# Attention block on a Trainium2 core: both products of an output projection issued ahead of the fourth score

**Profiler page.** The page is one execution under the profiler, slowest core; times in us unless marked ns, Lnnn a source line. Parts: engine busy times, 40 slices in busy tenths (PEclk is TensorE's granted clock), DMA queues, the critical chain, the costliest instruction groups (busy, mean ns, idle before and its releaser), DMA issues.

```text
span 4333.3 us, 62126 instructions
## 1 busy us (share of the span) xinstructions
PE 4151.4 (96%) x23200; PEld 2364.7 (55%) x23200; DVE 3227.3 (74%) x3334; ACT 2692.4 (62%) x4837; POOL 3664.7 (85%) x1608
## 2 busy tenths in 40 slices
PE   6999999999999999999999999999999999999996
PEld 4555555555555555555555555555555555555542
DVE  6777777777777777777777777777777777777772
ACT  3666666666666666666666666666666666666653
POOL 1888888888888888888888888888888888888885
PEclk7999999999999999999999999999999999999997
DMA  5233233243333332343432332423433323333321
GB/s 164 58 90 86 53 93 94 70 97 77 78 93 84 78 90 59 83 95 82 98 72 69 93 93 69 98 61 78 107 79 87 89 56 87 93 74 93 79 50 39
DMA packets 173195, 356.54 MB, mean 82 GB/s; under 512 B 32992, under 2 KB 72032, under 8 KB 172896
## 3 DMA queue, kind: packets, MB, share of 16 engines
q1 hardware_dynamic: 172896, 352.58, 33.8%
HBM read 77.21 MB, written 38.27 MB: 27 GB/s over the span
## 4 chain that ended last, share of the span: by engine, by line
PE 72%; DVE 13%; DMA 6%; SPq 5%; issue 3%; ACT 0%; POOL 0%; POOLq 0%; ACTq 0%
PE ps_s L643 20%; PE ps_m L658 18%; PE ps_o L671 12%; DVE row_neg L609 9%; PE ps_x L734 7%; DMA q_stack<-max_lo 5%; PE ps_x L715 5%; PE ps_x L743 3%; PE ps_x L693 3%; PE ps_x L699 2%; DVE parts L526 2%; SPq L286 2%; PE ps_x L723 1%; SPq L285 1%; DVE y L535 1%
## 5 line engine op out<-in xcount | busy, mean ns | idle before, releaser
L411 POOL TENSOR_TENSOR sums<-sums,probs 128x1024 f32<-128x1024 f32 x1280 | 3005.4, 2385 | 0.8 <-ACT probs L489 0.8
L609 DVE TENSOR_REDUCE row_neg<-ps_m 128x1 f32<-128x1024 f32 x2048 | 2425.1, 1214 | 747.0 <-PE ps_m L658 743.8
L489 ACT ACTIVATE probs<-ps_s 128x512 f32<-128x512 f32 x4096 | 2282.2, 599 | 1118.5 <-PE ps_s L643 1107.6
L643 PE MATMUL ps_s<-q_stack,k_stack 98*128 98x512 f32 x4096 | 1593.5, 447 | 29.4 <-DMA q_stack<-max_lo 20.2
L658 PE MATMUL ps_m<-k_stack,q_stack 96*128 96x512 f32 x4096 | 1132.8, 397 | 23.0 <-DVE row_neg L609 22.9
L411 POOL TENSOR_TENSOR sums<-probs 128x1024 f32<-128x1024 f32 x256 | 606.9, 2388 | 625.5 <-ACT probs L489 625.5
L643 PEld LDWEIGHTS ps_s<-q_stack,k_stack 98*128 98x128 f32 x4096 | 729.5, 188 | 706.1 <-ACT probs L489 380.1
L671 PE MATMUL ps_o<-probs,v 128*32 128x512 f32 x8192 | 990.9, 601 | 0.0
L658 PEld LDWEIGHTS ps_m<-k_stack,q_stack 96*128 96x128 f32 x4096 | 768.3, 190 | 215.1 <-DVE row_neg L609 53.3
L671 PEld LDWEIGHTS ps_o<-probs,v 128*32 128x32 f32 x8192 | 214.4, 109 | 436.2 <-issue 384.9
L715 PE MATMUL ps_x<-attn,wo 128*128 128x512 f32 x512 | 265.0, 599 | 3.5 <-DVE attn L561 2.7
(11 more groups left out here) (86 smaller groups left out, 2062.7 us busy)
## 6 DMA issues: line engine op xcount, KB each, us to landing
q_stack<-parts SPq DMA_DIRECT2D x256, 256.0 KB, 4.1
k_stack<-parts SPq DMA_DIRECT2D x256, 256.0 KB, 4.4
scratch<-in_x SPq DMA_DIRECT2D x32, 1024.0 KB, 8.9
q_stack<-parts SPq DMA_DIRECT2D x256, 128.0 KB, 4.4
k_stack<-parts SPq DMA_DIRECT2D x256, 128.0 KB, 4.0
y<-in_x SPq DMA_DIRECT2D x32, 1024.0 KB, 5.0
scratch<-stat_q SPq DMA_DIRECT2D x256, 128.0 KB, 2.7
out_y<-y SPq DMA_DIRECT2D x32, 1024.0 KB, 10.8
```

Source lines behind the costliest of these rows:

```text
L411: pool.tensor_tensor(acc, first, probs[:, u % PRING, cols], ALU.add).then_inc(summed, 1)
L489: act.activation(probs[:, u % PRING, j * HALF:(j + 1) * HALF], ps_s[:, j % 2, :], ACT.Exp, scale=SCALE).then_inc(exp_done, 1)
L609: dve.tensor_reduce(row_neg[:, step % 2, c:c + 1], ps_m[:, c % 2, :], mybir.AxisListType.X, ALU.max, negate=True).then_inc(chunk_maxed, 1)
L643: pe.matmul(ps_s[:, j % 2, :], k_stack[0:ROWS, s // 2, j, t * P:(t + 1) * P], q_stack[0:ROWS, s // 2, s % 2, j, :], start=True, stop=True) ...
```

**Starting point.**

| what | before |
|---|---|
| median time of 3 runs | 4332.58 us |
| the profiled execution: its own time | 4335.07 us |
| the profiled execution: span | 4333.3 us |
| mean granted TensorE clock | 0.987 |
| PE (TensorE matmul) busy | 4151.4 us, 96% |
| PEld (TensorE weight load) busy | 2364.7 us, 55% |
| DVE (VectorE) busy | 3227.3 us, 74% |
| ACT (ScalarE) busy | 2692.4 us, 62% |
| POOL (GpSimd) busy | 3664.7 us, 85% |

**Reference program.**

```python
qkv = jnp.einsum('balc,adc->bald', xa, W_in) + b_in[None, :, None, :]
q, k, v = jnp.split(qkv, 3, axis=-1)          # each reshaped to (b, A, L, NH, dh)
scores = jnp.einsum('balhd,bamhd->bahlm', q * scale, k)
attn = jax.nn.softmax(scores, axis=-1)
o = jnp.einsum('bahlm,bamhd->balhd', attn, v).reshape(b, A, L, c)
o = jnp.einsum('balc,adc->bald', o, W_out) + b_out[None, :, None, :]
y = o + xa
mu = jnp.mean(y, axis=-1, keepdims=True)
var = jnp.mean((y - mu) ** 2, axis=-1, keepdims=True)
y = (y - mu) * jax.lax.rsqrt(var + EPS) * gamma + beta
```

**Modification.** When the output projection is asked for with part 0, between the third and the fourth score, it now issues both products (t = 0 and t = 1). With part 1, behind the fourth score, it does nothing. The query/key and value projections keep their two parts.

```diff
-            IN_PARTS = ("qk", "v", "outproj")
+            IN_PARTS = ("qk", "v")
...
                 elif kind == "outproj":
-                    half, m, t = i // 2, i % 2, part
-                    if part == 0:
-                        pe.wait_ge(res_loaded, pair.at(N_RES, N_RES))
-                        pe.wait_ge(o_normed, pair.at(STEPS, 3 + half))
-                    ins = pe.matmul(bank, wo[:, t, m * P:(m + 1) * P],
-                                    attn[:, t, half * HALF:(half + 1) * HALF], start=(t == 0), stop=(t == CT - 1))
+                    half, m = i // 2, i % 2
+                    pe.wait_ge(res_loaded, pair.at(N_RES, N_RES))
+                    pe.wait_ge(o_normed, pair.at(STEPS, 3 + half))
+                    for t in range(CT):
+                        ins = pe.matmul(bank, wo[:, t, m * P:(m + 1) * P],
+                                        attn[:, t, half * HALF:(half + 1) * HALF], start=(t == 0), stop=(t == CT - 1))
```

**After the run.** The kernel now needs 2.0% more time.

| kernel | median | runs | ratio to before, 95% interval |
|---|---|---|---|
| before | 4331.86 us | 4329.71 to 4340.25 | |
| after | 4416.95 us | 4410.07 to 4426.86 | 1.0195 [1.0170, 1.0219] |

The change makes the kernel 85 us slower, 2.0%. The profiled execution took 4418.55 us, its span is 4415.7 us, and the mean granted clock is 0.987, as before. TensorE's busy time rose from 4151.4 to 4176.8 us (25 us), so its idle time rose from 181.9 to 238.9 us (57 us). The busy times of VectorE, ScalarE and GpSimd are unchanged.

A forecast was written before the change was run, and what follows sets the result against it. The prediction took TensorE, busy 96% of the span, as the bound: 126 x 0.73 = 92 us added to 4333 gave 4425 us, taken as 4422 us because short waits may swallow some, with a range of 4385 to 4442.

The forecast's parts named there:

- 126 places: Slots 27 and 29 of 32 pairs, slots 3 and 5 of 31 turns: 64 + 62 = 126 slots losing 0.73 us each.
- TensorE has no slack: Whole kernel: TensorE is busy 96% of the span at clock 0.99, so steady-part stops are paid in full.
- The fourth exponential comes one product, 0.86 us, later: At the output projection: a product of 0.86 us ahead of the fourth score moves its exponential from 2034.59 to 2035.45.
- Nothing then covers it: Next slot's second score: only one 0.23 us score covers its wait; load after 0.67 us, maxima 0.33 later, 0.73 us lost.
- A few waits swallow some of it: VectorE, ScalarE and transfers shift with TensorE; a few short waits for them may swallow some, 4425 to 4422 us.
- The strongest rival: Second score's wait hidden, VectorE work after projection 0.23 us earlier at 126 places: 29 us, 4304 us; faster by over 0.3%: 0.03.

**Why the prediction was right.**

The main cause: the change leaves the second score of the slot behind each output projection waiting for the fourth exponential, whose PSUM bank it writes next. (A slot is the work on 128 keys: four scores, which alternate between two banks, an exponential of each, and the matmuls for row maxima, called the maxima here.) At 126 places TensorE loses some 0.7 us each, 85 us in all. The prediction said 4422 us (4385 to 4442), and 4417 us was measured.

- **TensorE has no slack, so its stops are paid in full.** Right. It was busy 96% before, the clock stayed at 0.987, and the 86 us by which first and last score moved apart (4204.3 to 4290.3) became 85 us of time.
- **The fourth exponential comes one product, 0.86 us, later.** Right. From the third score to that exponential it was 1.52 us before (2033.07 to 2034.59) and 2.38 us after (2067.13 to 2069.51).
- **Nothing then covers it.** Right, with some luck in a size. The score of 0.23 us is all that stands between the fourth score and the one that needs the bank. The load of that score came 0.65 us behind the exponential's start, where 0.67 was taken, and the maxima started 0.35 us behind the load, where 0.33 was taken from the first pair. The two errors cancel, and the sum, 0.73 us, is what the timeline shows. But the 0.67 us was read at a place where TensorE lost nothing: from the second product to the maxima it took 1.33 us (2034.39 to 2035.72), which is the product (0.86) and two scores (0.23 each). The load came when its turn came, and the reading could only bound the hand-over from above. It was near because that exponential ended at 2035.19, just ahead of the load at 2035.26. Of the 0.73 us, about 0.62 is the wait and 0.11 a weight load that could not run ahead. The idle time of the profile shows only 0.46 of it, because the modelled end of the matmul ahead covers the rest.
- **126 places.** Right: the profile has 125 more such waits than before, and where the fourth exponential was shortened at these places, it shows 126 short ones.
- **A few waits swallow some of it, 92 to 89 us.** The direction was right, the reason not. It was not a wait for VectorE that shrank: that one grew, from 0.37 us (before) to 0.41 us at the maximum row behind slots 28 and 4. Scores three and four of the slot that follows pass on to the weighting products in 0.56 us, where they took 0.61. Between the third score of slot 27 and that of slot 29 the kernel takes 8.69 us, against 7.98 before, so 0.71 us is lost. From the third score of slot 29 to that of slot 31 it takes 8.19 us (2075.82 to 2084.01), against 7.53 (2041.05 to 2048.58), so 0.66 us. Their mean, 0.685 us, x 126 is 86 us, as first and last score show. The 3 us put down for this term were a guess without a row behind it, and 6 were found (92 to 86); that the difference is small in the total is luck. The last 1 us lies within the scatter of the runs.
- **The strongest rival, that the projection done 0.23 us earlier helps VectorE.** It did not. VectorE takes the projection's result behind its next row maximum, and that maximum waits for a matmul of the slot after, which came later: from the third score to the start of VectorE's work on the result it is 5.19 us now (2067.13 to 2072.32), against 4.46 before (2033.07 to 2037.53). The kernel before, then the kernel after:

```profile
2036.39 1.22 DVE L609 TENSOR_REDUCE row_neg<-ps_m 128x1 f32<-128x1024 f32 x1 [1.22 <-PE ps_m L658]
2037.53 0.74 DVE L535 SCALAR_TENSOR_TENSOR y<-ps_x,bias,y 128x512 f32<-128x512 f32 x1
```

```profile
2071.17 1.23 DVE L609 TENSOR_REDUCE row_neg<-ps_m 128x1 f32<-128x1024 f32 x1 [1.94 <-PE ps_m L658]
2072.32 0.74 DVE L535 SCALAR_TENSOR_TENSOR y<-ps_x,bias,y 128x512 f32<-128x512 f32 x1
```

The runs leave no room for another main cause. With both products moved behind the fourth score, still back to back, the kernel took 4347 us, and 4330 us when half the columns of the exponential that the fourth score then waits for were left out too. With 0.23 us of other matmul work put in front of the waiting score the changed kernel took 4394 us, while the kernel before with the same move took 4332 us, no different from without it. With the fourth exponential shortened by 0.22 us, by leaving out half its columns, the changed kernel took 4393 us, and with both edits 4371 us.

The Trainium skill, "TensorE: Matmul & The Clock Gate", section "Step-by-step: what each phase is for", says that TensorE pulls weight loads ahead of matmuls in flight, if the row groups do not conflict or the load goes to the background buffer. The trace agrees where no wait stands: from one score to the next it is 0.23 us with a load of 0.19 us between them. At the waiting score the load stood behind the wait as well (load and matmul both at 2070.16), and the next matmul came 0.35 us later.

The Trainium skill, "ScalarE: Activation LUTs", section "Rules for kernel authors", budgets about 0.3 us for an activation whose bias is a pointer operand, and 0.83 ns for each element. The slope agrees: 599 ns for 512 columns and 383 ns for 256 is 0.84 ns a column. The fixed part agrees roughly for the one activation over 512 columns that takes a bias from a tile: 691 - 512 x 0.84 = 261 ns. The exponentials, to which the program gives none, have less, 599 - 512 x 0.84 = 169 ns:

```profile
L433 ACT ACTIVATE parts<-ps_x,bqk 128x512 fp32r<-128x512 f32 x250 | 172.8, 691 | 12.1 <-PE ps_x L734 8.9
```

**What to carry to other kernels.**

Where two PSUM banks alternate between TensorE and another engine, as here, work placed between the fills is what hides the drain of a bank. Before moving it, count at each fill how much work stands between the start of the drain two fills back and this fill, and compare that with the drain plus the hand-over (here 0.65 us from the exponential's start to the weight load). In this kernel it paid to spread such work on both sides of a fill: as one block it lost 85 us ahead of the fourth score and 14 us behind it.

**What the runs showed of the hardware.**

A wait that sits on a matmul's weight load cost more than the idle time that the profile reports. The reported idle was 0.46 us a place where the starts gave 0.73. With one matmul moved into the wait and the exponential shortened, the reported waits fell back to the 9 us of the kernel before, while the starts still gave 0.29 us a place and the kernel took 38 us more. The starts of matmuls are to be compared, not the idle time in front of them. Part of it lies behind the wait: the matmul that follows the waiting one starts 0.34 to 0.35 us behind the held load, where these matmuls of 512 columns otherwise start 0.23 us apart, so 0.11 us more. The trace can also name such a wait "issue", as at the fourth score with the products behind it; when half the columns of the second exponential were left out, the 14 us went away, which shows what it was.
